# Softmax of the attention blocks: the row maximum subtracted on VectorE and one exponential for four heads, in place of four exponentials with the maximum as bias

### What is the reference?

```python
q = l2norm(q) * qs
k = l2norm(k) * ksc
q, k = rotary_xpos(q, k)
sim = jnp.einsum('bhwid,bhwjd->bhwij', q * 8.0, k)
mask = (i < j) | (i > j + WINDOW) | (j == -1)
sim = jnp.where(mask, -jnp.finfo(sim.dtype).max, sim)
attn = jax.nn.softmax(sim, axis=-1)
out = jnp.einsum('bhwij,bhwjd->bhwid', attn, bv)
```

### What was edited?

The mask step keeps the scores with their sign (scale 1) and takes the row maximum. A new step on VectorE subtracts the maximum from the four heads of a half in one instruction, with the maximum broadcast over the row. ScalarE then takes one exponential over the four heads, with scale 8 and no bias. A new semaphore per half links the two, and the mask step waits for it before it writes its buffers again. The new step stands behind the cast of a later block (`shifted`) in the LO half, and right behind the mask step in the HI half.

```diff
-        s_S, s_mx, s_P, s_PT, s_PTc, s_O, s_rinv, s_on = (
-            [kit.sem(f"{n}{r}") for r in range(2)] for n in ("S", "mx", "P", "PT", "PTc", "O", "rinv", "on"))
+        s_S, s_mx, s_sub, s_P, s_PT, s_PTc, s_O, s_rinv, s_on = (
+            [kit.sem(f"{n}{r}") for r in range(2)] for n in ("S", "mx", "sub", "P", "PT", "PTc", "O", "rinv", "on"))
...
             def exp(b, r):
-                wait(act, s_mx[r], b + 1)
+                wait(act, s_sub[r], b + 1)
                 wait(act, s_PT[r], b)
-                for j in range(4):
-                    e = act.activation(pr[r][:, j, :], sm[r][:, j, :], ACT.Exp, scale=-1.0, bias=mx[:, r, j:j + 1])
-                e.then_inc(s_P[r], 1)
+                act.activation(pr[r][:, :, :], sm[r][:, :, :], ACT.Exp, scale=8.0).then_inc(s_P[r], 1)
...
                 wait(dve, s_S[r], b + 1)
                 wait(dve, s_P[r], b)
+                wait(dve, s_sub[r], b)
                 dve.memset(gate[:, r:r + 1], 0.0)
                 for j in range(4):
                     m = dve.tensor_tensor_reduce(out=sm[r][:, j, :], in0=p_s[r][:, 128 * j:128 * j + 128], in1=mask[:, :],
-                                                 scale=-8.0, scalar=-3 * MASKED, op0=ALU.add, op1=ALU.min,
+                                                 scale=1.0, scalar=3 * MASKED, op0=ALU.add, op1=ALU.max,
                                                  accum_out=mx[:, r, j:j + 1])
                 m.then_inc(s_mx[r], 1)
+
+            def below_max(b, r):
+                wait(dve, s_mx[r], b + 1)
+                dve.tensor_tensor(sm[r][:, :, :], sm[r][:, :, :], mx[:, r, :, None].to_broadcast([N, 4, N]),
+                                  ALU.subtract).then_inc(s_sub[r], 1)
...
                     masked(b, LO)
                     if exists(b + 4):
                         shifted(b + 4, u)
+                    below_max(b, LO)
...
                     masked(b, HI)
+                    below_max(b, HI)
                     if after_group(i, u):
                         add_group(i - 1)
                     else:
```

### What does the profiler show before the change?

One profiled execution on the slowest core, in us unless ns is written; L12 is line 12 of the kernel. 1 busy time (PEld: TensorE's weight loads), 2 busy tenths in 40 slices (PEclk: granted clock), 3 DMA queues, 4 the chain that ended last, 5 costly groups with the idle time before them and its releaser, 6 DMA issues. The chain is left out here.

```text
span 1372.9 us, 21381 instructions
## 1 busy us (share of the span) xinstructions
PE 1060.7 (77%) x5601; PEld 823.7 (60%) x5601; DVE 871.8 (63%) x2818; ACT 718.9 (52%) x1505; POOL 870.5 (63%) x618
## 2 busy tenths in 40 slices
PE   5564009995566658999999986996999999997787
PEld 3331008995455546777777764664777777775554
DVE  5998006776444447787777861565877877772465
ACT  2333003442222237888888872435888888884332
POOL 1777763444777749898888861216988888981210
PEclk9655558998555559999999996998999999998899
DMA  9941117773112100000000000000000000000001
GB/s 273 260 124 54 51 44 197 248 247 125 52 52 53 52 24 1 1 0 0 0 0 0 0 1 1 1 0 1 1 1 0 0 0 0 0 0 1 8 23 31
DMA packets 82608, 66.09 MB, mean 48 GB/s; under 512 B 21394, under 2 KB 69756, under 8 KB 82556
## 3 DMA queue, kind: packets, MB, share of 16 engines
q1 hardware_dynamic: 74220, 48.49, 12.5%
q0 software_dynamic: 8192, 16.76, 4.4%
q10 hardware_dynamic: 144, 0.25, 0.1%
HBM read 33.84 MB, written 31.65 MB: 48 GB/s over the span
## 5 line engine op out<-in xcount | busy, mean ns | idle before, releaser
L965 POOL TENSOR_TENSOR at_rn<-at_ss,at_minus_half 128x16 f32<-128x16 f32 x64 | 242.3, 3787 | 79.4 <-DVE at_ss L1213 77.4
L1150 ACT ACTIVATE at_pr<-at_sm,at_mx 128x128 f32<-128x128 f32 x512 | 162.4, 391 | 22.1 <-DVE at_mx L1241 22.0
L288 POOL DMA_INDIRECT xbuf<-ds_x1tok,ds_dest x128 | 129.7, 1013 | 69.1 <-issue 41.2
L780 POOL DMA_INDIRECT rc_rows<-obuf,r_ix x128 | 123.7, 966 | 49.1 <-issue 38.7
L1033 PE MATMUL at_p_s<-at_kT,at_qT 128*128 128x256 f32 x512 | 139.1, 395 | 9.3 <-ACT at_kT L1143 4.2
L974 POOL TENSOR_TENSOR at_qn<-at_t 128x1024 f32<-128x1024 f32 x62 | 145.8, 2351 | 0.0
L1241 DVE CUSTOM_DVE_ANT_0 at_sm<-at_p_s,r_mask 128x128 f32<-128x128 f32 x512 | 117.5, 284 | 36.7 <-issue 36.5
L1050 PEld LDWEIGHTS at_p_o<-at_vaug,at_prT 128*128 128x128 f32 x1024 | 130.3, 194 | 12.6 <-ACT at_prT L1156 7.8
L1050 PE MATMUL at_p_o<-at_vaug,at_prT 128*128 128x65 f32 x1024 | 130.8, 271 | 5.9 <-ACT at_prT L1156 4.1
L978 POOL TENSOR_TENSOR at_qn<-at_qn,at_rn 128x1024 f32<-128x1024 f32 x62 | 118.1, 1905 | 8.9
L887 ACT ACTIVATE rc_hr<-rc_p_w,r_bias 128x32 f32<-128x32 f32 x128 | 36.8, 288 | 140.0 <-PE rc_p_w L870 140.0
(11 more groups left out here) (216 smaller groups left out, 2622.9 us busy)
## 6 DMA issues: line engine op xcount, KB each, us to landing
xbuf<-ds_zero SPq DMA_DIRECT2D x5, 2048.0 KB, 16.4
ex_xe<-xbuf SPq DMA_DIRECT2D x32, 320.0 KB, 3.1
obuf<-ex_oe SPq DMA_DIRECT2D x32, 320.0 KB, 2.3
ex_we<-in_L_ffn_w SPq DMA_DIRECT2D x96, 64.0 KB, 2.6
ds_xtok<-in_x SPq DMA_DIRECT2D x4, 512.0 KB, 5.8
xbuf<-ds_x1tok,ds_dest POOLq DMA_INDIRECT x128
r_xc<-in_x SPq DMA_DIRECT2D x4, 512.0 KB
rc_rows<-obuf,r_ix POOLq DMA_INDIRECT x128, 2.5
```

Source lines behind the costliest of these rows:

```text
L288: pool.indirect_dma_start(xbuf, bass.IndirectOffsetOnAxis(ap=dest[:, b, k:k + 1], axis=0), x1tok[:, b, :], None, bounds_check=SLOTS - 1, o ...
L780: pool.indirect_dma_start(rows[:, u, k, :], None, obuf, bass.IndirectOffsetOnAxis(ap=r.ix[:, c, k:k + 1], axis=0)).then_inc(s_g[u], 16)
L965: pool.tensor_tensor(rn[:, u, :], ss[:, u, :], minus_half[:, :], ALU.pow).then_inc(s_rn, 1)
L1150: e = act.activation(pr[r][:, j, :], sm[r][:, j, :], ACT.Exp, scale=-1.0, bias=mx[:, r, j:j + 1])
```

### How fast was the old version?

| | |
|---|---|
| time, median of 3 | 1371.91 us (1371.63 to 1374.66) |
| the profiled execution's own time | 1374.66 us |
| its span | 1372.9 us |
| TensorE busy | 1060.7 us (77%) |
| VectorE busy | 871.8 us (63%) |
| ScalarE busy | 718.9 us (52%) |
| GpSimd busy | 870.5 us (63%) |
| exponentials of the softmax | 512, 162.4 us on ScalarE |
| masking with row minimum | 512, 117.5 us on VectorE |

### What was predicted before the run?

Nearly full engines in the attention phases bound the kernel, with at most 34 us of TensorE's wait for exponentials to gain. About 10 us surviving, less some 6 for the group ends, gave 1368 us, range 1349 to 1390.

### Did it help?

The kernel now needs 0.67% more time.

The changed kernel takes 1383.59 us (median of 4 runs, 1379.57 to 1384.46) against 1371.77 us before: a ratio of 1.0067, interval 1.0043 to 1.0091. It is slower by 0.7%.

A forecast was written before the change was run, and what follows sets the result against it.

The forecast's parts named there:

- What bounds the kernel: Attention phases: every engine nearly full; only TensorE's wait for the exponentials, 0.53 us per block, at most 34 us, can be gained.
- What the change removes and adds: Per block: two runs of four exponentials (1.28 us) become single activations (0.60); two VectorE subtractions of 0.65 us are added.
- a third of the 34 us would survive: Over 64 attention blocks: about 10 us of TensorE's wait for the exponentials, at most 34, ends as gain.
- the other two thirds: Rest of the 34 us gain, taken as lost to stalls that a VectorE with less slack hands on.
- the cast of 1.63 us: VectorE's cast ahead of the low subtraction, stretched to 1.63 us while a GpSimd product of 1.91 us runs.
- The ends of the groups: Last block of 16 groups: subtraction delays ScalarE, already waiting 1.36 us for the maximum; +0.2 to +0.5 us each, 3 to 8.
- The way to the other side: VectorE fills three ordinary blocks per group, 0.35 us longer over 48; group ends cost 0.2 more: about 1390 us; slower 0.39.

### Why was the prediction wrong?

The prediction said 1368 us and faster; the kernel took 1383.59 us, inside the range of 1349 to 1390 and on the other side of 1371.77.

**The main cause.** In three of four blocks (called ordinary; the fourth also carries the output projection) the pace went from the exponentials to GpSimd. For each block GpSimd works four operations: the sum of the rotated q and k, their product with the inverse norms, the power that gives these norms, and the low part of the input (the input less VectorE's cast of it). Run without a gap they took 8.67 us before, under the 9.18 us of a block. The two new subtractions on VectorE read two operands from SBUF, the on-chip memory, and a GpSimd product or low part that starts while one runs waits for it: the product took 2.31 us in place of 1.90 and the low part 0.71 in place of 0.41. With 0.03 us on the sum that makes 9.41 us, and 9.41 us is what the second and third block of a group then took (the first 9.05). VectorE's own list fills the same 9.41 us, but 1.16 us of that are its waits for GpSimd (its cast of the input 0.92 us in place of 0.22, its floor of the sums of squares 0.63 in place of 0.17). What the shorter exponentials gave was lost beneath it: 0.2 to 0.3 us more per ordinary block, 0.71 us per group of four, 4.5 us in each attention phase. Three measurements carry this. With the HI subtraction alone only the low part was long, with the LO subtraction alone only the product was. With GpSimd's product cut to a sixteenth the change was worth 12.8 us instead of costing 12 (1361.00 against 1373.78 us). And in the kernel before, with no subtraction at all, a longer power that brought GpSimd's loop to 9.65 us gave blocks of 9.65 us and 1395.78 us. The Trainium skill's page "SBUF — State Buffer", under "Who interferes with whom", has it that a VectorE instruction with two SBUF inputs contends with a GpSimd instruction that reads SBUF, and that the order of issue decides which of the two is blocked. The traces agree in both orders: a product that started 0.14 us behind the subtraction took 0.41 us longer, and with GpSimd's power cut from 16 to 8 columns a subtraction that came behind GpSimd's sum took 2.25 us in place of 0.69.

**What bounds the kernel: half right.** The prediction had TensorE waiting 0.53 us per block for the exponentials, at most 34 us to be had. That wait was real, and it went (10.9 to 1.9 us in 200). I saw every engine nearly full, but looked for the next limit on VectorE alone. GpSimd was busy 85.0 of 100 us, and back to back it needed 8.67 us of a 9.18 us block: 0.51 us was all the room there was.

**What the change removes and adds: right.** The sizes of the new instructions held. One exponential over four heads took 0.63 us (I said 0.60), a subtraction 0.70 (0.65), and VectorE went to 91.9% (91).

**The step that failed: that a third of the 34 us would survive.** The prediction took the other two thirds for stalls that a VectorE with less slack hands on. I had seen the cast of 1.63 us beside GpSimd's product and took it for a tax on VectorE that would grow a little. It was free before: with the product cut to a sixteenth in the kernel before, the casts took 0.22 us (0.27 at most) and the kernel kept its time (1373.78 us, ratio 1.0004). What mattered was the other direction, VectorE's subtraction holding GpSimd: 8.67 to 9.41 us per block, 0.74 us, which appears nowhere in the sum of the prediction. In the net, nothing of the 34 us survived.

**The ends of the groups: mis-sized.** The prediction charged 0.2 to 0.5 us for the last block of each of 16 groups, as ScalarE waits there for the row maximum; that block went from 11.96 to 11.99 us. ScalarE's wait for the maximum grew there to 3.13 us, but TensorE was busy with the output projection until 697.86 us in any case, and the exponential that followed was 0.65 us shorter.

**The way to the other side: right in kind, wrong in the engine.** The prediction's strongest case for a slower kernel was ordinary blocks 0.35 us longer each, because VectorE fills them, and about 1390 us. They became 0.27, 0.23 and 0.21 us longer. Yet it was not VectorE's own work: with the HI subtraction kept and the LO one undone, half of the added work, the kernel took 1357.29 us, 1.3% faster than before; and with VectorE's division moved ahead of the sine products, which took TensorE's wait for it away, the three ordinary blocks took 27.82 us against 27.87, though GpSimd's loop grew with that order from 9.41 to 9.55 us.

**What stays open.** With the power over 14 columns the second and third block of a group in the changed kernel fell from 9.41 to 9.23 us, as GpSimd's loop did, but the whole took 1385.31 us. At the end of the first attention GpSimd's sum had come 0.07 us ahead of the HI subtraction, which then took 2.83 us; TensorE waited 1.96 us, its granted clock went from 1.00 to 0.50, and the last three steps from block to block took 5.4 us more than in the changed kernel. That the wait let the clock fall is the order of events in the trace and not shown by a run of its own. The same run has GpSimd's sum at 2.8 us in ordinary blocks: there the HI subtraction started at 677.87 us behind the low part, took 0.89 us, and the sum that started at 678.18 took 2.83 us in place of 2.38. Subtractions placed clear of GpSimd's reading operations were not tried.

### What carries over to other kernels?

Before moving work to VectorE, add up the neighbour's loop as well: if GpSimd's operations run back to back in nearly the length of a block, a VectorE instruction with two SBUF inputs that overlaps them can take room that the busy share does not show. Ask of each stall in the trace whether anything waits behind it; a long cast that nothing waits for costs nothing, and a wait of 0.4 us on the engine that sets the pace costs all of it. And try the halves of a symmetric change apart: here one half alone was worth 1.3%, both together cost 0.7%. Last, a shorter operation on the engine that sets the pace can bring two others into each other's way: with GpSimd's power cut from 16 to 8 columns the kernel took 1419.17 us.

### What did the runs show of the hardware?

- The wait between VectorE and GpSimd depends on which starts first, and it is lopsided in size: GpSimd lost 0.3 to 0.4 us when its low part or its product came behind a subtraction of 0.7, VectorE lost 1.6 us when its subtraction of 0.69 came behind GpSimd's sum of 2.34 (2.25 us in all). A GpSimd power cut by 1.3 us made the changed kernel 35.6 us slower in this way (1419.17 against 1383.59 us).
- VectorE got in between two GpSimd operations: its cast, waiting since 671.96 us, ended at 672.88, right behind the sum that ended at 672.80; the subtraction followed at 672.80, and the product, put down as started at 672.94, had to wait for it. The records count such waiting as busy time, on both engines.
- GpSimd's power did not go with its columns: 2.48, 3.43, 3.74, 4.21 and 4.69 us for 8, 14, 16, 19 and 22 columns beside the same VectorE rotation, some 0.16 us a column on top of 1.2; how much of that 1.2 is waiting for the rotation was not taken apart. I had taken it as proportional, which made two forecasts miss their size.
- TensorE's granted clock fell to its lower level (0.50, 1.2 GHz) after a wait that VectorE and GpSimd made: in the changed kernel with the power over 14 columns it was 1.00 up to 808 us, TensorE waited 1.96 us until 808.75, and 810 to 812 us show 0.50.
- Four exponentials over 128x128 ran in 1.28 us in a row, one over 128x512 took 0.63.
